# A sparse graph layer with layer norm on one core: two tiles moved wholly into the end phase, the last two pairs in one norm group

## What was changed

Tiles 22 and 23 are no longer visited during the stream: all three of their segments are added in the end phase, as for tiles 24 to 31. With that, ScalarE has no sums of these tiles to copy between the end of the stream and its scaling of x; the code of ScalarE's loop is as before. The gathers are as many and in nearly the same order. Four selection matrices (tiles 24 and 25, segments 0 and 1) are built during the stream. The order of pairs in the end phase changes, and with it the groups: the pair of tiles 22/23 stands fourth, 24/25 fifth, 26/27 ninth, and the last two pairs share a group (five groups instead of six). In the last pair VectorE normalises both halves, where ScalarE did the second one.

```diff
-FULL_FROM = 24
+FULL_FROM = 22
-END_GROUPS = ((0, 1, 2, 12), (3, 4, 5, 6), (7, 8, 9, 13), (10, 11), (14,), (15,))
+END_GROUPS = ((0, 1, 2, 11), (12, 3, 4, 5), (13, 6, 7, 8), (9, 10), (14, 15))
-S_FIRST = 36
+S_MORE = 8
...
-    ahead = [(R, s) for R in range(FULL_FROM, FULL_FROM + BATCH) for s in range(NS - 1)]
-    order[TILES - 3] = ahead[:AHEAD] + order[TILES - 3]
-    order[TILES - 2] = ahead[AHEAD:-1]
+    ahead = [(R, s) for R in range(FULL_FROM, TILES - BATCH) for s in range(NS - 1)]
+    assert not order[TILES - 3]
+    order[TILES - 3], order[TILES - 2] = ahead[:AHEAD + CAP], ahead[AHEAD + CAP:-1]
...
-    built = sorted((R, s) for R, segs in stage_segs[:N_EARLY] for s in segs)
+    more = [(FULL_FROM + n // 2, n % 2) for n in range(S_MORE)]
+    built = sorted([(R, s) for R, segs in stage_segs[:N_EARLY] for s in segs] + more)
     S_EARLY = len(built)
-    built += [(stage_segs[k][0], s) for k in [*end_stages, *last_stages] for s in stage_segs[k][1]]
+    built += [(stage_segs[k][0], s) for k in [*end_stages, *last_stages] for s in stage_segs[k][1]
+              if (stage_segs[k][0], s) not in more]
...
-            sp.wait_ge(y_ok, PAIRS)
+            sp.wait_ge(half_ok, 2)
             sp.dma_start(out_v[ENDS[-1] // 2][:, 1, :], z_pair(PAIRS - 1, 1, 1)).then_inc(last_st, 16)
...
             def normal(k):
                 act.wait_ge(shift_ok, group_of[k] + 1)
-                for v in range(k // (PAIRS - 1), 2):
+                for v in range(2):
...
-            for k in range(turned, PAIRS):
+            for k in range(turned, PAIRS - 1):
...
-                for _ in visits_of(t - 2 if t < TILES - 1 else TILES - 3 if t == TILES + 1 else TILES):
+                for _ in visits_of(t - 2):
                     add_rows(stage)
...
             k = PAIRS - 1
-            nc.vector.tensor_scalar(z_pair(k, 0, 1), z_pair(k, 0, 1), stat(k, 18), stat(k, 20),
-                                    ALU.mult, ALU.add).then_inc(half_ok, 1)
+            for v in range(2):
+                nc.vector.tensor_scalar(z_pair(k, v, 1), z_pair(k, v, 1), stat(k, 18 + v), stat(k, 20 + v),
+                                        ALU.mult, ALU.add).then_inc(half_ok, 1)
```

More of the change, by code:

```diff
@@ L741, in _ @@
                 build(stage_segs[k][0])
-            assert n_built == S_EARLY + S_FIRST
             def check_lists():
```

## The program it belongs to

```python
def gnn(x, adj, weightr, weightd, bias):        # x 4096x256, adj 4096x4096 of 0 and 1, sparse
    A = adj + jnp.eye(N)
    deg = A.sum(axis=1)
    dinv = jnp.where(deg > 0, jax.lax.rsqrt(deg), 0.0)
    A = A * dinv[:, None] * dinv[None, :]
    h = jnp.concatenate([x[:2048] @ weightr, x[2048:] @ weightd], axis=0)
    return jax.nn.leaky_relu(A @ h + bias, negative_slope=0.01)

out = layernorm(x + gnn(x, adj, weightr, weightd, bias), axis=-1)   # eps 1e-5
```

## The kernel as it stood

| | |
|---|---|
| median of 3 runs | 285.54 us (285.22 to 285.97) |
| profiled execution | 285.56 us, span 284.1 us |
| busy: PE, DVE, ACT, POOL | 166.3, 242.9, 200.9, 119.2 us |
| chain that ended last | DMA 33%, DVE 31%, ACT 14%, issue 11%, PE 5% of the span |
| indirect gathers on GpSimd | 94 in the trace, 996 ns each, 0.30 us between two of them |
| granted clock of TensorE | 0.82 mean over the span |

### Its profile

The page is one execution under the profiler, slowest core; times in us unless marked ns, Lnnn a source line. Parts: engine busy times, 40 slices in busy tenths (PEclk is TensorE's granted clock), DMA queues, the critical chain, the costliest instruction groups (busy, mean ns, idle before and its releaser), DMA issues.

```text
span 284.1 us, 2974 instructions
## 1 busy us (share of the span) xinstructions
PE 166.3 (59%) x684; PEld 126.8 (45%) x684; DVE 242.9 (85%) x538; ACT 200.9 (71%) x280; POOL 119.2 (42%) x166
## 2 busy tenths in 40 slices
PE   1426346065161999634940998767537897797800
PEld 1314234044141788523830886656425473474600
DVE  0698879999999997998899999798789499999970
ACT  2557777887888897989888677769874936244660
POOL 6001101011042850251062777577767777777300
PEclk9999675565757599875995799999968999999775
DMA  7999999999999999999999999999843434747541
GB/s 225 397 422 415 412 421 419 406 422 421 411 414 405 415 397 418 415 408 406 418 419 397 418 403 396 408 401 398 329 122 93 104 102 130 220 124 223 169 155 42
DMA packets 32346, 93.17 MB, mean 328 GB/s; under 512 B 4035, under 2 KB 16966, under 8 KB 32326
## 3 DMA queue, kind: packets, MB, share of 16 engines
q1 hardware_dynamic: 23542, 76.56, 67.5%
q0 software_dynamic: 4608, 12.59, 14.2%
q10 hardware_dynamic: 4176, 3.80, 3.9%
HBM read 84.54 MB, written 8.39 MB: 327 GB/s over the span
## 4 chain that ended last, share of the span: by engine, by line
DMA 33%; DVE 31%; ACT 14%; issue 11%; PE 5%; SPq 2%; ACTq 1%
DMA s_raw<-in_adj_dram 33%; DVE s_found L661 12%; ACT s_junk L352 7%; DVE s_raw L765 4%; DVE s_raw L762 4%; DVE s_stats L767 4%; PE s_bank L450 3%; ACT s_x_all L333 3%; SPq L268 2%; DVE s_stats L790 1%; ACTq L319 1%; DVE s_reach L682 1%; ACT s_acc L313 1%; ACT s_diag L327 1%; DVE s_raw L708 1%
## 5 line engine op out<-in xcount | busy, mean ns | idle before, releaser
L661 DVE FIND_INDEX8 s_found<-s_ones,s_raw 128x8 uint32<-128x1416 f32 (+1 forms) x96 | 150.8, 1581 | 0.0
L352 ACT ACTIVATE s_junk<-s_raw 128x4120 bf16<-128x4120 f32 x31 | 112.8, 3638 | 29.0 <-DMA s_raw<-in_adj_dram 28.8
L599 POOL DMA_INDIRECT s_ring<-rows,s_lane_idx x94 | 93.6, 996 | 29.8 <-issue 22.3
L450 PE MATMUL s_bank<-s_weights,s_x_cols 128*128 128x256 f32 x128 | 50.6, 564 | 67.6 <-ACT s_x_cols L306 47.1
L450 PEld LDWEIGHTS s_bank<-s_weights,s_x_cols 128*128 128x128 f32 x128 | 35.0, 286 | 77.6 <-issue 65.9
L607 POOL TENSOR_SCALAR s_deg<-s_sums 128x2 f32<-128x2 f32 x15 | 3.3, 220 | 111.3 <-ACT s_junk L352 111.2
L489 PE MATMUL s_bank<-s_acc,s_ident 128*128 128x256 f32 (+1 forms) x122 | 45.1, 453 | 4.2 <-ACT s_acc L370 4.2
L503 PE MATMUL s_bank<-s_ring,s_raw 128*128 128x256 f32 x92 | 25.7, 396 | 9.7 <-DMA s_ring<-rows,s_lane_idx 7.6
L503 PE MATMUL s_bank<-s_ring,s_spread 128*128 128x256 f32 x96 | 28.6, 387 | 0.0
L489 PEld LDWEIGHTS s_bank<-s_acc,s_ident 128*128 128x128 f32 x122 | 23.1, 197 | 7.7 <-ACT s_acc L370 4.7
L503 PEld LDWEIGHTS s_bank<-s_ring,s_raw 128*128 128x128 f32 x92 | 16.2, 192 | 22.6 <-issue 11.8
(11 more groups left out here) (84 smaller groups left out, 176.0 us busy)
## 6 DMA issues: line engine op xcount, KB each, us to landing
s_raw<-in_adj_dram SPq DMA_DIRECT2D x64, 704.0 KB, 11.7
s_raw<-in_adj_dram SPq DMA_DIRECT2D x32, 640.0 KB, 9.2
s_x_all<-in_x_dram SPq DMA_DIRECT2D x8, 512.0 KB, 12.6
out_dram<-s_raw SPq DMA_DIRECT2D x15, 256.0 KB, 3.2
rows<-s_acc ACTq DMA_DIRECT2D x29, 128.0 KB, 7.2
s_ring<-rows,s_lane_idx POOLq DMA_INDIRECT x94, 5.7
rows<-s_acc SPq DMA_DIRECT2D x3, 128.0 KB, 2.4
s_weights<-in_L_gnn_weightr_dram SPq DMA_DIRECT2D x1, 256.0 KB, 8.4
```

Of the source, the lines that this page charges most:

```text
L352: nc.scalar.activation(junk[:, :], raw[:, t % RAW, :], ACT.Abs, accum_out=sums[:, t:t + 1]).then_inc(sum_ok, 1)
L450: i = nc.tensor.matmul(h_banks[m % 2][:, v * C:(v + 1) * C], x_cols[:, m % 2, v * KC + k, :], weights[:, side, k, :], start=(k == 0), stop ...
L599: nc.gpsimd.indirect_dma_start(rows, None, tables[s], bass.IndirectOffsetOnAxis(ap=lane_idx[:, R * NS + s:R * NS + s + 1], axis=0)).then_i ...
L661: return nc.vector.max_index(found[:, t // BATCH % 2, t % BATCH, s, :], ones[:, 0:K], seg_cols(t, s, K))
```

## Forecast, written ahead of the run

The prediction took VectorE to bound the kernel's end before the change, then gathers and TensorE's two heavy pairs up to the fifth pair. Terms +1.1 - 1.0 - 0.4 + 0.8 = +0.5, plus 0.15, gave 286.2 us; range 284.9 to 287.4.

## On the chip

The edit hardly moved the run time (+0.27%).

The changed kernel takes 286.15 us (median of 19 runs, 285.45 to 287.80); the kernel before, in as many runs beside it, 285.54 us. The ratio is 1.0027, with a 95% interval of 1.0014 to 1.0039: 0.8 us slower (the two medians differ by 0.6 us), a small loss that is clear of the noise. The profiled execution took 286.04 us with a span of 284.5 us.

What follows compares the result with a forecast made beforehand.

Steps and rivals of the forecast that it cites:

- The early start is lost at once: End phase: VectorE starts 2.4 us earlier, near 221.6 us, but starts the fifth pair 1.1 us later, near 235.6 us.
- No gap from there on: End phase from the fifth pair on: VectorE has no gap again.
- The end: Last pairs' shift, square root and stores: terms of -1.0, -0.4 and +0.8 us.
- one shift less: Very end, on VectorE: one group less takes away 1.0 us of shift.
- a square root that no longer queues behind ScalarE's normal: Very end, on ScalarE: the square root no longer waits behind the pair before, about 0.4 us of a 0.90 us wait.
- the stores: Very end: last halves' stores queue behind pair 14's, one more issue of about 0.4 us, some 0.4 us for twice the bytes.
- The colder TensorE: TensorE after its idle time at the stream's end: a colder start costs 0.15 us.
- The case feared most: TensorE idle from 214 to 219 us, granted 1.2 GHz into the two heavy pairs: up to 4 us more, 289 us.

## Review

### Why the prediction was right

The forecast was 286.2 us, a loss of 0.7 us, with "same" as the likeliest outcome (0.44); measured were 286.15 us and a ratio of 1.0027 (1.0014 to 1.0039), a loss of 0.8 us.

**The main cause.** The loss comes from two pairs of tiles that follow each other in the end phase, 22/23 and 24/25, each with six gathered matmuls (the "heavy" pairs). TensorE needs 4.31 us for each, VectorE 2.5 us for a pair, and VectorE waits 1.50 us before the first and 1.48 us before the next. The first wait uses up most of the earlier start (the first heavy pair starts 0.36 us before the same place in the kernel before, 231.38 against 231.74 us); the second makes it a loss. With nothing changed but the order, so that two other pairs stand between them, the kernel took 284.74 us, 0.9971 of the kernel before where the change as made took 1.0027: 1.6 us, more than the whole loss. The change is two changes of opposite sign. The tiles alone, with the old end, took 286.86 us (1.0050, about +1.4 us); the new end alone, with the tiles as before, took 284.99 us (0.9977, -0.65 us). Their sum, +0.8 us, is what the whole change measured; each is known to about half a microsecond, so that it fits this well is luck.

**The early start is lost at once: right.** The prediction let VectorE start its end phase near 221.6 us instead of 224.07 and lose the lead by the fifth pair. It started at 222.01 us. The third pair was to end with a gather near 226.4 us, then the heavy pairs near 230.7 and 235.1 us; ScalarE copied them out from 230.69 and 235.01 us. The fifth pair was forecast at 235.6 us and started at 235.62, against 234.52 before. That it came out to 0.02 us is luck, for two reasons. The prediction priced a heavy pair at 4.5 us, from its first start to its last end, but two of these from 226.4 us end at 235.4, which gives 236.0 us and a loss of 1.5; its times go by 4.3 and 4.4 us, and the pairs took 4.31. And VectorE's last find of ones in the streamed matrix (the stream's last find) ran at 206.40 us in this profile and at 206.60 before: counted from it, the fifth pair lost 1.30 us and not 1.10. In all four kernels with the tiles moved that find ran 0.2 to 0.7 us earlier than in the two with them visited in the stream (206.60 both times); with one profile each, whether the change does that is not shown. What is right in the term by its reasoning is that it did not stop at the wait that the change removes (5.74 us of ScalarE), but asked what ends last next: first the gathers, which GpSimd issues at the same pace as before (994 ns each on average against 996, most with 0.30 us between), then TensorE.

**No gap from there on: right.** After the fifth pair no VectorE instruction of the changed kernel waits until the last square root, so the 1.10 us reach the last pair as 1.22 us. With the heavy pairs apart the gain of 1.87 us at the fifth pair was 1.91 us at the last normalisation.

**The early start itself is worth nothing that these runs can show.** With the heavy pairs apart the kernel measured 0.9971 (0.9957 to 0.9984) of the kernel before, but the new end alone, without moving any tile, gave 0.9977 (0.9961 to 0.9993). So, as far as these intervals tell, what that order gains over the kernel before is the end's. Counted from the stream's last find, the fifth pair came after 27.81 us with the heavy pairs apart and after 27.92 us before: a gather still ends the third pair, and the one heavy pair behind it makes VectorE wait 1.78 us.

**The end: right in sum, the parts mis-sized.** The prediction had -1.0 us for one shift less, -0.4 us for a square root that no longer queues behind ScalarE's normal, and +0.8 us for the stores, -0.6 us in all; the new end alone measured -0.65 us. In the traces, from the last pair's first VectorE instruction to the start of the last normalisation, the first two terms came to -1.44 us (5.81 to 4.37 us). The stores came to more: from the start of that normalisation to the last issue it is 2.04 us where it was 0.83, so +1.2 us. The queue waits for pair 14's two normals, 1.09 us on ScalarE, and then issues three stores in 0.37, 0.47 and 0.45 us. The prediction named these normals but gave the wait for them no price: the queue's first issue comes 1.11 us behind the start of the last normalisation, where it was 0.44. That would leave a gain of 0.2 us, not 0.65, though 0.2 still lies in the interval of the new end alone (0.2 to 1.1 us): single profiles don't resolve this, since the time from the last issue to the span's end went from 6.35 to 7.29 us between the profiles of these kernels. So that the terms for the end summed to the measured 0.65 us may be luck in part. With the two half stores put ahead of pair 14's store, the last issue came 0.84 us earlier, but the time, 286.04 us (1.0006, 0.9990 to 1.0023), does not say how much of that is gained.

**The colder TensorE: 0.15 us forecast, 0 to 0.6 us seen.** Without the visits of tiles 22 and 23 TensorE was idle for 5.14 us, until 218.68 us, and stayed at half its clock (1.2 of 2.4 GHz) longer. The stretches before and after (columns: length, busy time of PE, PEld, DVE, ACT and POOL, granted clock, DMA share, GB/s), the kernel before first:

```profile
215.00:218.50 3.50, 2.80 (x11) 1.73 (x10) 3.50 (x19) 1.53 (x6) 2.86 (x4) 1.00 0.40 112
218.50:222.00 3.50, 2.34 (x7) 1.15 (x8) 1.20 (x6) 3.50 (x10) 2.76 (x3) 1.00 0.39 98
222.00:224.00 2.00, 1.46 (x5) 0.80 (x6) 0.00 (x0) 2.00 (x6) 1.39 (x3) 1.00 0.32 90
```

The same stretches of the changed kernel, and the next one:

```profile
215.00:218.50 3.50, 0.00 (x0) 0.00 (x0) 3.50 (x19) 3.18 (x8) 2.72 (x5) 0.50 0.34 100
218.50:222.00 3.50, 3.08 (x6) 1.72 (x7) 0.19 (x1) 0.58 (x1) 2.77 (x3) 0.50 0.39 109
222.00:224.00 2.00, 2.00 (x7) 1.32 (x6) 1.92 (x4) 0.00 (x0) 1.51 (x2) 0.64 0.26 72
224.00:226.00 2.00, 1.77 (x7) 0.89 (x6) 1.55 (x5) 1.81 (x6) 1.70 (x2) 1.00 0.44 125
```

And of the kernel with the tiles alone, where the full clock came latest:

```profile
222.00:224.00 2.00, 2.00 (x5) 1.22 (x5) 1.93 (x4) 0.00 (x0) 1.70 (x2) 0.50 0.23 66
224.00:226.00 2.00, 2.00 (x6) 1.13 (x5) 1.00 (x4) 1.41 (x5) 1.56 (x2) 0.68 0.46 129
```

In the changed kernel the clock was full before the third pair's last gather landed, so TensorE (PE) still waited for that gather, as this row of its timeline shows (L505 is a gathered matmul), and the cold start cost the heavy pairs nothing:

```profile
225.68 0.67 PE L505 MATMUL s_bank<-s_ring,s_raw 128*128 128x256 f32 x2 [0.23 <-DMA s_ring<-rows,s_lane_idx]
```

With the tiles alone there was no such wait, and the third pair ended 20.4 us after the stream's last find, against 19.8 us in the changed kernel: 0.6 us. The case feared most, half clock into the heavy pairs (289 us), shows in no profile here, and no execution of any of these kernels took longer than 287.9 us.

**Why one shift less is worth a whole microsecond.** A shift is five linked instructions on 2 to 8 numbers per partition, of 0.16 to 0.20 us each and about 0.20 us apart, almost whatever the group's size: 128x2 took 0.16 us and 128x8 took 0.17. Five of them are the 1.0 us. The Trainium skill, in "VectorE: DVE Perf Modes", section "The TRN2 errata — SBUF-src ops pay a fixed extra latency per instruction", gives (N + 151)/0.96 ns for an fp32 tensor_tensor add of N elements, exact for N of 512 and 2048. The trace agrees at 512: 0.69 us for the 128x512 addition of x, where the formula gives 691 ns. An estimate by it for N = 8, which the section does not cover, is 166 ns; the trace shows 0.17 us for a 128x8 tensor_tensor.

### What to carry to other kernels

When a change takes away the wait ahead of the bounding engine, follow the order of the producer behind it: here the lead of 2 us was gone after two heavy items in a row and became a loss, and putting two light ones between them took 1.6 us back with the same work. What stood then, a gain of 0.8 us, was no more than the other part of the change gives alone (0.65 us): behind the wait that was taken away stood others, for a gather and for the first heavy pair. Share the small fixed-cost steps of the last items if they are on the chain, but count the stores that then come ready together behind one queue. A change that joins two parts is best timed by its parts, since a gain of 0.65 us and a loss of 1.4 us together look like a change that does little.

### What the runs showed of the hardware

TensorE was granted the full clock at moments that differed by more than 2 us between kernels with the same work in this stretch, after an idle time of 5.1 to 5.3 us in each: the granted clock (share of 2.4 GHz) of 222 to 224 us was 0.64 in the changed kernel, 0.94 with the heavy pairs apart and 0.50 with the tiles alone, where 224 to 226 us still show 0.68. The changed kernel with only its last stores in another order, so with the same instructions up to there, showed 0.50 and then 0.81, where the changed kernel showed 0.64 and 1.00: with one profile of each, the moment is not settled by the program alone. At half clock the own rows of a pair took 1.71 us, at full clock 0.86.
